# Feed-forward stage on one core: pixel blocks turned by VectorE in place of identity products, a pipelined chunk loop, the gated product kept in PSUM

## The diff under test

1. **Loads.** `mix` and `tok` are no longer loaded whole. The 112 pixels are cut into blocks of 32 (`slot`; the fourth has 16 pixels of one line pair and 16 of the next). A block of 32 channels x 32 pixels goes to one quarter of the partitions: partition = pixel within the block, free = channel group and line pair. Channels 0 to 127 of `mix` and `tok` have a tile each (`ffn_mix_low`, `ffn_tok_low`), and the four quarters of `ffn_mix_tok_ends` hold channels 128 to 191 of `mix` and of `tok`. An image takes 60 DMAs of 32 or 16 partitions instead of 2, all on SP's queue; a slot is filled for the next image as soon as its last chunk is turned.
2. **Turning.** VectorE's transpose of 32 x 32 blocks (three for a chunk, 128x448 each) takes the place of the 16 identity products. It reads every word 28 words behind the last. ScalarE then reads `mix` from SBUF instead of PSUM, and the subtraction for the rest of the first 128 channels moves from VectorE to GpSimd.
3. **Order.** The chunk loop is a pipeline: in step s TensorE makes the receptance of chunk s+1, then six times a hidden group of chunk s+1 and the output products of chunk s for one hidden group; the receptance ends of chunk s+1 stand after the third. Hidden has three banks, outputs 2 x 2, receptance one.
4. **End of a chunk.** The gated product is written back to PSUM; the sum with `tok` undoes the reversed pixel order and goes to a tile that holds a whole image. SP stores half an image at a time: 4 stores an image instead of 14.

TensorE, its products in order:

```diff
+            def outputs(i, n, h):
...
+                if h == 0:
+                    pe.wait_ge(g_ready, at(i, 2, 2 * n + 2 + 2))
+                    pe.wait_ge(res_done, at(i, 2, 2 * n + 1))
+                pe.wait_ge(kl_ready, at(i, HT, HT * n + h + 1 + KW))
...
+            def body(i, s):
+                more = exists(i, s + 1)
+                if more:
+                    receptance(i, s + 1)
+                for h in range(HT):
+                    if more:
+                        hidden(i, s + 1, h)
+                    if s >= 0:
+                        outputs(i, s, h)
+                    if more and h == 2:
+                        receptance_end(i, s + 1)
```

ScalarE (`high_of_mix` makes the high parts of `mix`, `rest_of_r` and `rest_of_out` copy the second halves of the ends, `gate_end` is the sigmoid of the receptance ends) and GpSimd:

```diff
+            def body(i, s):
+                if exists(i, s + 1):
+                    gate_low(i, s + 1)
+                    for h in range(HT):
+                        square(i, s + 1, h)
+                        if h in (1, 2):
+                            high_of_mix(i, s + 2, h == 2)
+                        if h == 3:
+                            rest_of_r(i, s + 1)
+                        if h == 4:
+                            gate_end(i, s + 1)
+                if s >= 0:
+                    rest_of_out(i, s)
...
+                for h in range(HT):
+                    pool.wait_ge(kh_ready, at(i, HT, HT * (s + 1) + h + 1))
...
+                    if h == 1:
+                        rest_of_mix(i, s + 2)
```

VectorE:

```diff
+            def turn_mix(i, n):
...
+                pattern, offset = pixels(n)
+                dve.transpose(XT[n % 2][:, :], free(XL[:, :], pattern, offset)).then_inc(xt_done, 1)
...
                 end = x1[n % 2]
...
+                dve.wait_ge(xh_ready, at(i, 2, 2 * n + 2))
+                dve.tensor_tensor(rounded(end[C1:2 * C1, :]), ET[0:C1, n % NCH, :], end[0:C1, :], ALU.subtract
+                                  ).then_inc(x1_split, 1)
...
+            def body(i, s):
+                if exists(i, s + 1):
+                    clip(i, s + 1, 0)
+                    turn_mix(i, s + 2)
+                    clip(i, s + 1, 1)
+                    turn_ends(i, s + 2)
+                    clip(i, s + 1, 2)
+                    rest_of_end(i, s + 2)
+                    clip(i, s + 1, 3)
+                    turn_tok(i, s)
+                    clip(i, s + 1, 4)
+                    sum_r(i, s + 1)
+                    clip(i, s + 1, 5)
+                else:
+                    turn_tok(i, s)
+                if s >= 0:
+                    finish(i, s)
```

More of the change, by code:

```diff
@@ L1473, in _ @@
             pe.wait_ge(w_split, 8)
[L1475 to L1483, removed]
             def product(bank, w, x, start, stop=False):
@@ L1496, in of_input @@
                 return product(bank, w1_lo, end[:, :], False, True)
[L1498 to L1540, removed]
-                    mm.then_inc(v_ready, 1)
@@ L1684, in _, with quadrant @@
+            turn_mix(0, 0)
+            turn_ends(0, 0)
+            rest_of_end(0, 0)
+            steps(dve, body)
         @block.sync
         def _(sp):
+            row = B * G * PJ
+            QG = BLK // G
+            def quadrant(t, q, slot, src, first, image, signal):
+                reversed_rows = src is mix_d
+                p0 = (80 - BLK * slot if slot < 3 else 0) if reversed_rows else BLK * slot
+                base = first * PXC * row + p0 * row
+                to = t[q * BLK:(q + 1) * BLK, slot * SLOT:(slot + 1) * SLOT].rearrange("p (g r) -> p g r", g=QG)
+                pieces = [(0, BLK, 0)] if slot < 3 else [(0, 16, 0), (16, 32, 1)]
+                for lo, hi, skip in pieces:
+                    run = G * PJ - skip
+                    sp.dma_start(to[lo:hi, :, 0:run],
+                                 dram(src, sp.snap(image * (G * PJ) + (base + skip)) if not isinstance(image, int)
+                                      else image * (G * PJ) + base + skip,
+                                      [[row, hi - lo], [PXC * row, QG], [1, run]])).then_inc(signal, 16)
@@ new lines, in store @@
+            def store(i, n):
+                half = 0 if n % NCH == 3 else 1
+                sp.wait_ge(res_done, at(i, 2, 2 * n + 2 + 4))
+                for c in range(2):
+                    where = [i * (2 * C * HW) + ((n // NCH) * C * HW + c * C0 * HW + half * HALF)]
+                    if not isinstance(i, int):
+                        where = [sp.snap(a) for a in where]
+                    sp.dma_start(dram(out, where[0], [[HW, (C0, C1)[c]], [1, HALF]]),
+                                 res[c][rows_of[c], half * HALF:(half + 1) * HALF]).then_inc(stored[half], 16)
@@ new lines, in body @@
+            def body(i, s):
+                for n, done, load in ((s + 2, et_done, load_mix), (s, tt_done, load_tok)):
+                    if n < 0 or n % NCH not in LAST or not exists(i, n + NCH):
+                        continue
+                    if load is load_mix:
+                        sp.wait_ge(xt_done, at(i, 1, n + 1))
+                    sp.wait_ge(done, at(i, 1, n + 1))
+                    load(image_of(i, n) + 1, LAST[n % NCH])
+                if s >= 0 and s % NCH in (3, 6):
+                    store(i, s)
```

337 lines of the change are left out of this document (211 added, 126 removed).

## The computation

```python
xf2 = xi.reshape(B, C, T).transpose(0, 2, 1)              # "mix"
kk = jnp.square(jax.nn.relu(xf2 @ ffn_wk.T))              # hidden
kv = kk @ ffn_wv.T
ffn_out = jax.nn.sigmoid(xf2 @ ffn_wr.T) * kv             # receptance gate
tok = tok + gamma2 * ffn_out
return tok.transpose(0, 2, 1).reshape(B, C, H, W)
```

## The kernel as it stood

| what | value |
|---|---|
| median of 3 runs | 5738.92 us (5737.85 to 5740.73) |
| profiled execution, its own time | 5746.31 us |
| its span | 5744.5 us |
| granted TensorE clock over the span | 0.938 of full speed |
| TensorE busy, whole span | 86% |
| VectorE, ScalarE, GpSimd busy | 64%, 63%, 62% |
| feed-forward stage | from 3927 us to the end |

### Its profile

The page is one execution under the profiler, slowest core; times in us unless marked ns, Lnnn a source line. Parts: engine busy times, 40 slices in busy tenths (PEclk is TensorE's granted clock), DMA queues, the critical chain, the costliest instruction groups (busy, mean ns, idle before and its releaser), DMA issues. The chain is left out here.

```text
span 5744.5 us, 78454 instructions
## 1 busy us (share of the span) xinstructions
PE 4958.8 (86%) x23504; PEld 3919.4 (68%) x23504; DVE 3658.5 (64%) x5126; ACT 3643.2 (63%) x7348; POOL 3557.9 (62%) x2995
## 2 busy tenths in 40 slices
PE   7979999979867776776767855997999999999999
PEld 7969999867724343443443434776888888888888
DVE  4423333377679999999999885774555555555555
ACT  0037777656667887877877874665555555555555
POOL 0037777667679888888888873774444444444444
PEclk9989999989988898888988877998999999999999
DMA  8977777599830321321323117996223223223220
GB/s 217 265 195 194 188 194 188 144 237 264 224 73 23 79 68 41 95 57 46 76 49 80 46 45 180 254 262 156 56 72 75 56 57 90 56 57 79 67 58 23
DMA packets 389352, 672.78 MB, mean 117 GB/s; under 512 B 21356, under 2 KB 347580, under 8 KB 369788
## 3 DMA queue, kind: packets, MB, share of 16 engines
q1 hardware_dynamic: 335296, 512.94, 38.4%
q10 hardware_dynamic: 53744, 156.21, 7.4%
HBM read 435.23 MB, written 233.87 MB: 116 GB/s over the span
## 5 line engine op out<-in xcount | busy, mean ns | idle before, releaser
L1617 POOL TENSOR_TENSOR hidden_part<-hidden_whole,hidden_part 128x448 fp32r<-128x448 f32 x672 | 753.0, 1158 | 1026.5 <-ACT hidden_part L1582 1026.0
L713 POOL TENSOR_TENSOR omni_in_part<-omni_norm,omni_in_part 113x448 fp32r<-113x448 f32 x384 | 607.3, 1592 | 207.4 <-ACT omni_in_part L772 203.6
L1486 PE MATMUL f_out_ps<-hidden_part,ffn_wv_parts 128*128 128x448 f32 (+1 forms) x3360 | 722.1, 370 | 0.7 <-POOL hidden_part L1617 0.7
L1486 PEld LDWEIGHTS f_out_ps<-hidden_part,ffn_wv_parts 128*128 128x128 f32 (+1 forms) x3360 | 578.5, 177 | 104.6 <-POOL hidden_part L1617 35.3
L1660 DVE TENSOR_SCALAR hidden_whole<-f_hid_ps 128x448 f32<-128x448 f32 x672 | 417.5, 622 | 251.8 <-POOL hidden_part L1617 150.8
L87 PE MATMUL omni_ps<-omni_in_part,omni_band_part 113*112 113x448 f32 x1152 | 440.0, 382 | 113.6 <-POOL omni_in_part L713 78.6
L1087 PE MATMUL proj_ps<-mixT_low,kvr_weights_low 128*128 128x448 f32 x672 | 355.6, 614 | 203.5 <-ACT k_all L1151 160.0
L1272 POOL TENSOR_TENSOR input_times_v<-input_factor,v_all 128x448 f32<-128x448 f32 x336 | 420.8, 1252 | 157.8 <-ACT input_factor L1156 143.4
L1089 PE MATMUL proj_ps<-mixT_ends,kvr_weights_ends 128*128 128x448 f32 x1008 | 513.3, 593 | 0.0
L87 PE MATMUL dw_ps<-dw_in_part,dw_band_part 112*112 112x432 f32 (+3 forms) x1344 | 474.5, 353 | 41.8 <-POOL dw_in_part L514 41.8
L88 PE MATMUL dw_ps<-dw_in_part,dw_band_part 112*112 112x432 f32 (+3 forms) x1344 | 474.9, 353 | 0.0
(11 more groups left out here) (182 smaller groups left out, 13287.7 us busy)
## 6 DMA issues: line engine op xcount, KB each, us to landing
xin<-x SPq DMA_DIRECT2D x16, 2352.0 KB, 13.1
x_pointwise<-xp ACTq DMA_DIRECT2D x16, 2352.0 KB, 18.7
dw_in<-x_pointwise SPq DMA_DIRECT2D x24, 1568.0 KB, 24.3
y_gelu<-dw_out ACTq DMA_DIRECT2D x24, 1568.0 KB, 13.2
omni_in<-y_gelu SPq DMA_DIRECT2D x24, 1568.0 KB, 23.0
att_mix<-omni_out ACTq DMA_DIRECT2D x24, 1568.0 KB, 12.7
residual_pairs<-y_gelu SPq DMA_DIRECT2D x16, 2352.0 KB, 11.9
tok<-residual_pairs SPq DMA_DIRECT2D x16, 2352.0 KB, 9.0
```

The costliest lines, as they stand in the source:

```text
L713: pool.tensor_tensor(rounded(inner(p[1])), z[u][:, :, cc, :], inner(p[0]), ALU.subtract).then_inc(in_split, 1)
L1486: return pe.matmul(bank, rounded(w), rounded(x), start=start, stop=stop)
L1617: pool.tensor_tensor(rounded(kk[n % 2][1][:, h, :]), whole[h % KW][:, :], kk[n % 2][0][:, h, :], ALU.subtract).then_inc(kl_ready, 1)
```

## On the chip

Faster: a run takes 3.1% less time than it did.

The changed kernel takes 5560.22 us (median of 4 runs, 5555.31 to 5561.67) against 5739.82 us before (4 runs): ratio 0.9686, 95% interval 0.9669 to 0.9703, 3.1% faster. Forecast were 5573 us, 5522 to 5722. The profiled execution has a span of 5558.9 us and a granted clock of 0.936 over it.

A forecast was written before the change was run, and what follows sets the result against it. TensorE bounded the old kernel; VectorE was to set the new pace, 14.20 us a chunk instead of 15.77. 5746.3 - 175.8 + 9.7 = 5580 us, less 7.4 for the median: 5573 us, range 5522 to 5722.

The forecast's parts named there:

- The price of a turn: VectorE's 128x448 transpose: 0.62 us as for a clip plus 0.46 for single words far apart, 1.08 us.
- The step of 10.91 + 3T: VectorE's step: thirteen known instructions, hand-overs and fixed waits make 10.91 us, plus three turns: 14.15 us.
- rival 1: VectorE's turns cost up to 0.95 us, so TensorE stays the bound at 13.77 us a chunk: 5525 us, chance 0.27.
- T: Time of one VectorE turn, taken as 1.08 us between bounds of 0.62 and 2.95.
- Rival 4: Slower: turns from 1.30 us with a GpSimd wait, or 1.59 without, make VectorE exceed the old chunk; chance 0.12.
- The terms inside: VectorE's step: 13 x 0.66 = 8.58 us, turns at T + 0.04, waits for ScalarE of 1.68 and 0.5 us.
- TensorE's floor: 68 products a chunk at a pitch of 0.2025 us, without identity products or stalls: 13.77 us.
- Its wait for the gate of the ends: TensorE waits some 0.4 us a chunk at the first output products; its busy share falls to about 97%.
- The meeting with GpSimd: VectorE's rest of the mix ends, both inputs in SBUF, waits 0.06 us and precedes GpSimd's third subtraction.
- Rival 2: From T = 1.14, VectorE's rest of the mix ends waits 1.1 us more for GpSimd's subtraction: 5713 us, chance 0.19.
- The ends and the loop: Stage head +1 us, pipeline's first and last steps +1.6, end +7.1; loop turns keep their 1.6 us excess.
- rivals 3 and 4: No gain, 15.68 us a step at T = 1.27, 5739 us, chance 0.04; slower through dearer turns, chance 0.12.

The follow-up runs named there:

- run 2: The changed kernel with all three turns reading 448 adjacent words instead of words 28 apart (output takes wrong pixels): 5531.63 us.
- runs 4 to 6: The changed kernel with one extra VectorE turn ahead of the rest of the mix ends, behind the fourth clip, or behind the first: 5557.38, 5649.29, 5660.59 us.
- run 5: The changed kernel with an extra VectorE turn of a weight tile behind the fourth clip: 5649.29 us, ratio 0.9841 against the kernel before.
- runs 7 to 9: The changed kernel with the rest of the mix ends one clip later; mix and ends turns one clip later; both: 5531.79, 5538.06, 5533.45 us.
- run 10: The changed kernel with eight more TensorE products a chunk ahead of each receptance: 5711.07 us, ratio 0.9953 against the kernel before.
- run 11: The changed kernel with the receptance ends directly behind the receptance, at the start of a step: 6154.33 us, ratio 1.072 against the kernel before.
- Run 3: The changed kernel with the gated product in two SBUF tiles instead of PSUM: 5556.50 us, ratio 0.968 against the kernel before.
- the run with both moves: The changed kernel with the rest of the mix ends behind the fourth clip and the mix and ends turns one clip later: 5533.45 us.
- run 7: The changed kernel with the rest of the mix ends moved from behind the third clip to behind the fourth: 5531.79 us, ratio 0.9635.

## Looking back

### Why the prediction was right, step by step

- **The price of a turn**, the one term that no row of before showed, was right in size (1.075 for 1.08 us) and in its reason: run 2 takes the distance away and leaves 0.63 us. That the distance costs VectorE 0.44 us and ScalarE 0.46 is measured; why the two are so close is not shown, and some luck may be in it. The row to go by was ScalarE's single words; VectorE's pairs of words at the same distance said nothing about single ones. Of the Trainium skill's two figures (Vector Engine (DVE) Microarchitecture Reference, section 5.2), 1.73 ns a column gave 0.92 and 2.5 ns gave 1.27 as estimates, with the 0.15 us that a clip takes beyond its columns; the trace lies between. The page of the Trainium skill states the 2.5 ns for both sources, or the output alone, and so not for this access.
- **The step of 10.91 + 3T** failed as a formula, though at T = 1.08 its 14.15 us was near the measured 14.06. It kept VectorE's waits fixed and added the turns. With T = 0.63 it gives 12.8; run 2 shows 13.61. Only the `mix` turn is in the ring; the ends' turn and the `tok` turn run while ScalarE is the late one, and VectorE's waits shrink by what they take (runs 4 to 6). So rival 1's threshold (T below 0.95) was worked out with a slope of 3 where it is 1: with 14.06 at 1.08, the ring would come down to TensorE's 13.83 at about 0.85 (an estimate). For a longer turn the slope rises: run 5 leaves the place behind clip 3 some 0.2 us to spare (1.0 us cost 0.80), and clip 2 ends at 4915.60, 0.1 us before ScalarE takes it. Rival 4's thresholds (1.30, 1.59) come from the same formula, and no run has a turn that long.
- **The terms inside** partly cancel, so that 14.15 came so near to 14.06 by luck. By the starts of all 16 instructions from 4911.87 to 4925.93, what follows a turn starts 1.00 to 1.01 us behind it, not 1.12: -0.34 us. The waits are 1.79, 0.94 and 0.31 us instead of 1.68, 0.53 and none, the third in front of the receptance sum: +0.83. The other thirteen take 8.00 us instead of 8.58: 0.66 holds within `finish`, while four pairs with a clip in them stand 0.49 to 0.54 us apart (the chunk of the earlier trace rows has one too, at 5203.38 and 5203.92). The sum is -0.09 on 14.15.
- **TensorE's floor** of 13.77 us, from the pitch of 0.2025, measured 13.83 in some passes of the loop and 14.05 in others (runs 7 to 9). Its wait for the gate of the ends was placed right. The busy share was the wrong measure for it: a product's record lasts 0.36 us and the next starts 0.20 us behind it, so a short stop does not lower the share. Before, it was 99.5% with 0.39 us of stalls a chunk, and 99.1% instead of some 97% does not say that TensorE waited less; the starts, 14.06 against 13.83, put it at some 0.2 us a chunk.
- **The meeting with GpSimd** costs 0.16 us a chunk, forecast 0.06. Rival 2's long wait did not come in the change, but its mechanism is real: the same instruction takes 1.335 us in run 10 and 1.394 in run 11. So the forecast of 0.1 us between the two outcomes was a narrow escape and no proof against the rival. Run 3 shows a meeting of 0.41 us that the ring hides.
- **The ends and the loop.** First receptance at 3955.9 instead of 1 us later than 3960.98: -6. Of these 1.8 us are scatter of the stages before: GpSimd's first row of the head starts at 3945.93, at 3947.73 before. From there to the first receptance it is 10.0 us in every changed kernel, 13.25 before, where 1 us more had been allowed. A turn of the loop costs 2.5 us, not 1.6: +6 for six. Behind the last product 8.9 us instead of 11.9: -3. With 112 x (14.20 - 14.05) = -17 this is -20 us, against 5580 forecast and 5560.7 measured for the profiled execution.

Rival 4's bound by the reciprocal was never near; rivals 3 and 4 fall with T.

### What to carry to other kernels

When two engines hand work to and fro within a step, follow the ring through both before adding up one of them: here the same 1.07 us instruction costs 0, 0.80 or 0.93 us by its place. When an instruction waits for another engine, try it one place later before the last place: here it saved 28 us behind clip 3, and behind clip 5 it became TensorE's wait at the next receptance and cost 91. A price that the trace doesn't have can be taken from the row with the same access pattern; here that row held even from another engine, which is one case and no rule.

### What was not expected of the hardware

TensorE has two paces at the same granted clock of 1.00 in stretches in which it never waits. Starts of the receptance in the run with both moves, one chunk apart, in two passes of the loop:

```profile
4222.79 0.78 PE L1514 MATMUL f_r_ps<-ffn_mix_part,ffn_wr_parts 128*128 128x448 f32 x3
...
4236.85 0.78 PE L1514 MATMUL f_r_ps<-ffn_mix_part,ffn_wr_parts 128*128 128x448 f32 x3
```

```profile
4726.86 0.77 PE L1514 MATMUL f_r_ps<-ffn_mix_part,ffn_wr_parts 128*128 128x448 f32 x3
...
4740.69 0.56 PE L1514 MATMUL f_r_ps<-ffn_mix_part,ffn_wr_parts 128*128 128x448 f32 x2
```

14.06 and 13.83 us for the same 68 products. A pass keeps its pace from its first chunk to its last, and which passes are slow differs from kernel to kernel. With 0.22 us x 112 = 25 us between all slow and all fast, this can be part of the spread of the versions that TensorE bounds (5523.61 to 5534.92 in run 7); what chooses the pace was not found. The stages before scatter as much: the first receptance lies between 3949.8 and 3960.3 us over the profiled executions of the changed kernels, so the share of each in the spread is not shown.

A turn of the loop costs 2.5 us where the ring sets the pace, but 0.5 to 1.0 us of TensorE's time in run 7, where the two engines can catch up; for the six turns that is some 11 us. From the first receptance to the end the two profiled executions differ by 31 us, 1603 against 1572. The first steps give another 3 us of it (the second interval between receptances falls from 17.57 to 14.41). The remaining 17 us would be 74 chunks at 13.83 instead of 14.06 us; in run 7 six passes of 14 chunks have that pace.
